# A two-layer transformer on one core: statistics and deviation one step sooner, expert-slot scatters one step later, normalised rows in three buffers

## The chip, the cores and the metric

One core of a Trainium2 chip runs the whole program in one launch. The metric is the device time of that launch in microseconds (us), the median of several runs. Five engines work side by side and meet only at semaphores: PE (TensorE, matmul), DVE (VectorE), ACT (ScalarE), POOL (GpSimd) and SP, which only issues transfers. Each engine takes its instructions strictly in the order in which the program lists them.

## The reference, cut to what matters

Input: 32 sequences of 256 tokens with 128 features. Two layers follow, each an attention and a mixture of eight experts, both with adaptive layer norm.

```
h = layernorm(x) * (1 + ca) + sa
x = x + ga * attention(h)      # layer 0: causal, rotary, 16 heads; layer 1: differential, 32 half-heads
h = layernorm(x) * (1 + cb) + sb
x = x + gb * experts(h)        # layer 0: top 2 of 8, gelu; layer 1: top 1 of 8 with capacity N/8, relu
```

`layernorm` is `(x - mean) / sqrt(var + 1e-5)` over the features. Every sequence has its own `sa, ca, ga, sb, cb, gb`.

## The kernel before

`X` (all tokens, 128 partitions by 64 rows of 128) stays on the chip. Four parts run one after the other: the attention of layer 0, its experts (a loop over tiles of 256 rows that were sorted by expert), the attention of layer 1, its experts. The change touches the two attentions, both written by `layer(L)` in each engine's block.

An attention is a software pipeline over the NB = 32 sequences ("batches"). Step `i` works on five batches at once: batch `i+2` is normed and projected (stage `s1`), `i+1` gets its row maxima (`s2`), `i` its scores, exponentials and values (`s3`), `i-1` its output projection (`s4`), and `i-2` its second norm, routing and scatter to the expert slots (`s5`). `stages(i)` tells which of them exist; steps run from -2 to 33, some of them in a hardware loop of three steps a pass (`steps`, `loop_first`, `loop_steps`), so that buffers turn by `ph = i % 3`. Within a step PE, ACT and DVE walk ten slots `s = 0..9`; DVE also has a finer place `k` in a slot, after the k-th maximum (`between(i, ph, s, k)`). POOL and SP have no slots, only an order. That order, written by hand, is the schedule.

The path of a batch through its first norm: DVE takes the statistics of its rows (`stats(b, 0, ...)`, L1228 and L1233), POOL turns them into deviation and shift (`rstd(b, 0, ...)`, four small operations, L1568 to L1577), ACT writes the normalised rows `XN` (`normed`, L727), PE transposes them (L914), ACT scales them to `HT` (L650), PE projects (L920, in layer 0 also the rotary half, L926), DVE (layer 0, L1292) or ACT (layer 1, L655) takes the result out; then it is split into three bf16 parts by ACT and POOL (L675, L1644, L688, and DVE L1306), which SP writes to memory and reads back re-tiled as `KU` and `QS` (L472, L480, L485). From `KU` DVE makes `KM` (L1330). With `QS` and `KM` there PE may begin the maxima of that batch, in slot 0 of the next step (L824 in layer 0, L820 in layer 1), and DVE reduces them (L1348). At the end of a step the maxima are negated (`NM`, L1252, L1256), transposed by PE (L980), written out and read back into `QS` (L441, L444) before the scores (L842) of the next step begin.

The second norm does the same for batch `i-2`: `stats(..., 1, ...)`, `rstd(..., 1, ...)` on POOL, `H2` by ACT (L727), two POOL operations (L1627, L1631), transposes and router on PE, `route` and `place` on DVE, which end in the slot numbers `SIDX` (`place_rows`, L1430 to L1471). POOL then scatters: in layer 0 the rows of `H2` themselves, four indirect transfers of 128 rows a batch (L1695); in layer 1 it first builds `GX` (L1683 to L1688, in the space of `WFC`) and scatters twice. Only then does POOL go on to the next step, which it begins with `rstd(i+2, 0)`. `place_rows` of a batch waits until the scatters of the batch before it have landed (`e_sc`).

Layer 1 begins each batch by adding the result of the experts of layer 0: POOL gathers two rows a token from `ys0` (`gather`, L1705, L1709), ACT and DVE weigh and sum them (`weigh` L722, `combine` L1478, L1483, L1487) into `X`. Only then (`e_x2`) can the statistics of that batch be taken. In step `i` POOL gathers for batch `i+3` after the attention output `AO` (L1659) and ahead of the residual add (L1670, which waits for DVE's `YG`, L1317); ACT weighs in slot 9, DVE combines in slot 9.

## Time and profile before

| | us |
|---|---|
| median of 3 runs (2700.65 to 2710.45) | 2706.49 |
| profiled execution, its own time | 2701.13 |
| its span, first to last instruction | 2699.3 |
| busy: PE, DVE | 2026.5, 1710.9 |
| busy: ACT, POOL | 1366.2, 1313.9 |

Durations below come from the one profiled execution. PE is busy for 75% of the span, but that is a mean over stages with different limits; a stretch of idle time of some engine says more, and what ended it.

### The profile page before, as it was taken

To read this page: it belongs to the slowest core of one execution; us is meant where nothing else is said; L and a number is where in the kernel's file an instruction comes from. 1 tells how busy PE (TensorE), PEld (TensorE's weight loads), DVE (VectorE), ACT (ScalarE), POOL (GpSimd) and SP (SyncE) were. 2 spreads that over 40 slices of the span, in tenths; PEclk is the share of its full clock that TensorE was granted. 3 is DMA by queue.
4 is the path that set the end of the run, shared out by engine and by line. 5 is a ranking of instruction groups with operands and counts; after the bars stand their busy time and mean duration, and the time that the engine had idled before them with its cause. 6 is when DMAs were issued, how large, how long until landed. Compare 5 with 4: busy or idle time off the path is not lost.

```text
span 2699.3 us, 62804 instructions
## 1 busy us (share of the span) xinstructions
PE 2026.5 (75%) x16390; PEld 1284.1 (48%) x16391; DVE 1710.9 (63%) x4514; ACT 1366.2 (51%) x2969; POOL 1313.9 (49%) x1808
## 2 busy tenths in 40 slices
PE   3667777777777739997687788888778887878644
PEld 2445454545454439996244444444444444444322
DVE  3566666666666532221787877887787788788322
ACT  1345454544444414443376666666667666666511
POOL 1144444444444431111255666666566666665646
PEclk6799888988899969998698999999999999999867
DMA  6122222222222123442221222222122222212133
GB/s 177 48 67 66 70 60 75 59 76 59 75 60 75 43 67 123 123 123 74 65 63 48 76 69 61 62 70 74 47 76 69 62 61 70 69 49 56 51 117 126
DMA packets 172297, 199.53 MB, mean 74 GB/s; under 512 B 32158, under 2 KB 135918, under 8 KB 172016
## 3 DMA queue, kind: packets, MB, share of 16 engines
q1 hardware_dynamic: 157680, 165.87, 21.6%
q0 software_dynamic: 14336, 30.50, 3.6%
q8 instruction: 105, 1.72, 0.3%
q14 instruction: 176, 1.44, 0.2%
HBM read 120.11 MB, written 79.27 MB: 74 GB/s over the span
## 4 chain that ended last, share of the span: by engine, by line
PE 34%; issue 20%; POOL 13%; DVE 12%; ACT 9%; DMA 4%; SPq 2%; ACTq 1%; POOLq 1%; DVEq 1%
PE CS L842 5%; PE OB L859 5%; PE CS L1031 5%; PE AB L820 5%; PE AB L1019 3%; ACT PT L706 3%; POOL xs L1695 3%; POOL RSTD L1570 2%; DVE MX L1348 1%; POOL QK L1641 1%; ACT PARTS L688 1%; POOL RES L1644 1%; DVE KM L1330 1%; PE CS L1019 1%; PE MI L920 1%
## 5 line engine op out<-in xcount | busy, mean ns | idle before, releaser
L1348 DVE TENSOR_REDUCE MX<-AB 128x2 f32<-128x512 f32 (+1 forms) x1408 | 934.2, 682 | 361.9 <-PE AB L820 198.5
L706 ACT ACTIVATE PT<-CS 128x512 f32<-128x512 f32 x1408 | 761.3, 600 | 186.5 <-PE CS L842 146.1
L842 PE MATMUL CS<-QS,KM 128*128 128x256 bf16 (+1 forms) x3072 | 552.4, 275 | 60.1 <-ACT PT L706 57.9
L820 PE MATMUL AB<-KM,QS 96*128 96x512 bf16 x1024 | 412.4, 415 | 54.2 <-DVE MX L1348 32.9
L842 PEld LDWEIGHTS CS<-QS,KM 128*128 128x128 bf16 x3072 | 285.5, 104 | 242.3 <-ACT PT L706 101.6
L859 PE MATMUL OB<-PT,VB 128*32 128x256 f32 (+1 forms) x6144 | 391.6, 373 | 0.0
L859 PEld LDWEIGHTS OB<-PT,VB 128*32 128x32 f32 x6144 | 162.9, 110 | 163.0 <-issue 89.8
L1670 POOL TENSOR_TENSOR X<-X,YG 128x256 f32 (+1 forms) x64 | 54.0, 843 | 303.8 <-DVE YG L1317 303.8
L820 PEld LDWEIGHTS AB<-KM,QS 96*128 96x128 bf16 x1024 | 104.2, 102 | 188.8 <-DVE MX L1348 127.5
L713 ACT ACTIVATE TOK<-MI 128x144 f32<-128x144 f32 x192 | 55.9, 291 | 263.0 <-PE MI L883 262.5
L1651 POOL TENSOR_TENSOR RMS<-RMS,NHALF 128x32 f32<-128x32 f32 x32 | 174.3, 5448 | 5.4 <-POOL RMS L1649 5.0
L883 PE MATMUL MI<-CON,OT 128*128 128x128 f32 x768 | 148.3, 326 | 27.3 <-issue 24.1
L1695 POOL DMA_INDIRECT xs<-H,SIDX x128 | 134.2, 1049 | 69.2 <-DVE SIDX L1441 35.1
L1330 DVE TENSOR_SCALAR KM<-KU,CON 128x2048 bf16<-128x2048 bf16 x192 | 144.5, 768 | 35.8 <-DMA KU<-parts_dram 32.5
L1709 POOL DMA_INDIRECT GY<-ys,GIS x128 | 136.9, 1069 | 61.5 <-issue 32.6
L1506 DVE TENSOR_TENSOR OT<-CS,KM 128x256 f32<-128x256 f32 x71 | 30.1, 425 | 207.9 <-PE CS L1031 207.9
L749 ACT ACTIVATE KM<-AB,BFC 128x256 f32<-128x256 f32 x214 | 89.7, 471 | 141.1 <-PE AB L1019 140.5
L1727 POOL COPY KM<-WFC 128x512 f32 x71 | 43.8, 617 | 223.3 <-PE AB L1019 112.4
L824 PE MATMUL AB<-KM,QS 96*128 96x256 bf16 x256 | 73.3, 385 | 103.4 <-DMA QS<-parts_dram 57.8
L735 ACT ACTIVATE OT<-OB 128x512 f32<-128x512 f32 x192 | 115.1, 600 | 59.3 <-PE OB L859 56.1
L883 PEld LDWEIGHTS MI<-CON,OT 128*128 128x128 f32 x768 | 108.4, 166 | 75.0 <-issue 44.1
L727 ACT ACTIVATE XN<-X,NMR,RSTD 128x128 f32 (+1 forms) x128 | 56.1, 485 | 168.9 <-POOL NMR L1577 168.5
(265 smaller groups left out, 3773.1 us busy)
## 6 DMA issues: line engine op xcount, KB each, us to landing
parts_dram<-PARTS SPq DMA_DIRECT2D x192, 128.0 KB, 2.0
QS<-parts_dram SPq DMA_DIRECT2D x384, 64.0 KB
MB<-mod_dram SPq DMA_DIRECT2D x64, 320.0 KB, 3.3
xs<-KM SPq DMA_DIRECT2D x32, 385.0 KB, 3.3
KU<-parts_dram SPq DMA_DIRECT2D x64, 192.0 KB
KM<-xs SPq DMA_DIRECT2D x71, 128.0 KB, 2.1
ys<-OT SPq DMA_DIRECT2D x71, 128.0 KB, 1.7
KU<-parts_dram SPq DMA_DIRECT2D x64, 128.0 KB
```

The lines of the kernel that those rows point to most:

```text
L706: nc.scalar.activation(PT[:, (2 * G + kb) % 4, g0 * w:g1 * w], CS[n % 3][:, :], ACT.Exp).then_inc(e_exp.sem, 1)
L735: nc.scalar.activation(OT[:, 2 * r:2 * r + 2, :].rearrange("p g t -> p (g t)"), OB[:, :], ACT.Copy).then_inc(e_ot.sem, 1)
L820: mm(bank[:, :].rearrange("p (j t) -> p j t", j=2), QS[0:ROWS, o, c, q * P:q * P + P], KM[0:ROWS, o, j:j + 2, c, :], start=True, stop=True ...
L842: x = mm(CS[n % 3][:, g * w:g * w + w], KM[:, o, j, c, kb * P:kb * P + P], QS[:, o, c, T - w:T], start=(g == 0), stop=bool(L), skip_group_ ...
L859: m = mm(OB[32 * g:32 * g + 32, (G % 2) * T + T - w:(G % 2) * T + T], VB[:, o, kb, head, :], PT[:, (2 * G + kb) % 4, g * w:g * w + w], sta ...
L883: m = nc.tensor.transpose(MI[:, P * x:P * x + P], OT[:, 2 * r + x // 2, P * (x % 2):P * (x % 2) + P], IDF)
L1031: m = mm(YB[r % 2][:, D * a:D * a + D], HTT[r % 2][:, FT * k + P * a:FT * k + P * a + P], WPR[k // 2][:, bass.ds((e + k % 2 * NEXP) * D, D ...
L1330: v.tensor_scalar(KM[:, o, j, :, :], KU[:, :, :], CON[:, C_HM + 2 * L + j:C_HM + 2 * L + j + 1], None, ALU.mult).then_inc(e_km.sem, 1)
L1348: v.tensor_reduce(dst, src, AX.X, ALU.max).then_inc(e_amax.sem, 1)
L1651: g.tensor_tensor(RMS[:, :], RMS[:, :], NHALF[:, :], ALU.pow).then_inc(e_rms.sem, 1)
L1695: g.indirect_dma_start(dst[:, :], bass.IndirectOffsetOnAxis(SIDX[:, q, k:k + 1], 0), GX[:, q, :] if L else H2[:, q, :], None, bounds_check ...
L1709: g.indirect_dma_start(GY[:, q, k, :], None, ys0[:, :], bass.IndirectOffsetOnAxis(GIS[:, q, k:k + 1], 0), bounds_check=TILES0 * FT - 1, oo ...
```

## The change

The first norm's statistics and deviation are taken one step sooner: in step `i` for batch `i+3`, DVE in slots 2 and 3 (layer 0) or 4 (layer 1), POOL after its part of `i+2` and `i-1`. ACT's `XN` moves from slot 1 to slot 0. The first batch's are taken ahead of the steps. In layer 1 all that feeds them moves too: the gather is for batch `i+4`, `weigh` goes from slot 9 to slot 1 and `combine` from slot 9 to slot 2, both still for `i+3`; two batches are gathered ahead of the steps, and SP loads the gate row for `i+4`. The scatters to the expert slots move from the end of step `i` (batch `i-2`) to step `i+1`, a sixth stage `s6` for batch `i-3`: in layer 1 all of it at the beginning of the step (`rows_out`), in layer 0 two scatters at the beginning and two after the deviation of `i+3` (`tokens_out`). `H2` is therefore held in three buffers, and there is one step more. The hardware loop begins at step 6 instead of 2 and runs 7 passes instead of 9.

```diff
@@ -166,7 +166,7 @@
         YG = sb("YG", [P, QB, D])
-        H2 = sb("H2", [P, QB, D])
+        H2 = sb("H2", [P, BUFS, QB, D])
         H2T = sb("H2T", [P, T])
@@ -319,7 +319,7 @@
         block = ctx.enter_context(nc.Block())
-        loop_first, loop_steps = 2, (NB - 4) // 3 * 3
+        loop_first, loop_steps = 6, (NB - 9) // 3 * 3
         attn_w = ["Wq", "Wk", "Wv", "Wo"]
@@ -329,15 +329,16 @@
                     step(i + r, (loop_first + r) % 3)
-            for i in range(loop_first + loop_steps, NB + 2):
+            for i in range(loop_first + loop_steps, NB + 3):
                 step(i, i % 3)
...
             if not isinstance(i, int):
-                return True, True, True, True, True
-            return i + 2 < NB, 0 <= i + 1 < NB, 0 <= i < NB, 0 <= i - 1 < NB, 0 <= i - 2 < NB
+                return True, True, True, True, True, True
+            return (i + 2 < NB, 0 <= i + 1 < NB, 0 <= i < NB, 0 <= i - 1 < NB, 0 <= i - 2 < NB,
+                    0 <= i - 3 < NB)
@@ -459,8 +460,8 @@
                                      ).then_inc(c_w, 16)
-                    if s1 and L:
-                        load_gb(i + 3)
+                    if L:
+                        load_gb(i + 4)
                     if s5 and L:
@@ -503,6 +504,7 @@
                     load_gb(0)
+                    load_gb(1)
                 steps(sp, step)
@@ -602,10 +604,10 @@
                         if s == 0 and L == 1 and isinstance(i, int) and i == -2:
-                            weigh(i + 2)
+                            weigh(0)
                         if s4 and s < GROUPS[L] // 4:
@@ -627,8 +629,8 @@
-                    if s1 and s == 1:
...
+                    if s1 and s == 0:
                         b = i + 2
@@ -638,9 +640,9 @@
                         wait(act, e_h2T, L, b - 1)
-                        wait(act, e_gx if L else e_sc, L, b - 1)
+                        wait(act, e_gx if L else e_sc, L, b - 3)
                         for q in range(QB):
-                            normed(H2[:, q, :], b, q, 1).then_inc(e_h1.sem, 1)
+                            normed(H2[:, (ph + 1) % 3, q, :], b, q, 1).then_inc(e_h1.sem, 1)
                     if s1 and s == 1 + L:
@@ -673,7 +675,7 @@
                         nc.scalar.activation(PARTS[:, 0, :], QK[:, :], ACT.Copy).then_inc(e_split.sem, 1)
-                    if s == 9 and L == 1 and (not isinstance(i, int) or i + 3 < NB):
+                    if s == 1 and L == 1 and (not isinstance(i, int) or i + 3 < NB):
                         weigh(i + 3)
@@ -930,7 +932,7 @@
                             for q in range(QB):
-                                m = nc.tensor.transpose(MI[:, P * q:P * q + P], H2[:, q, :], IDF)
+                                m = nc.tensor.transpose(MI[:, P * q:P * q + P], H2[:, (ph + 1) % 3, q, :], IDF)
                             m.then_inc(e_h2T.sem, 1)
@@ -1259,11 +1261,12 @@
-                    if L and s == 9 and (not isinstance(i, int) or i + 3 < NB):
-                        combine(i + 3, k)
-                    if s1 and s == 0 and L <= k < 2 + L:
-                        stats(i + 2, 0, e_x2 if L else None, e_stats, e_aggr, e_xn, k - L)
...
+                    if not isinstance(i, int) or i + 3 < NB:
+                        if L and s == 2:
+                            combine(i + 3, k)
+                        if (s, k) in ((4, 0), (4, 2)) if L else (s, k) in ((2, 2), (3, 2)):
+                            stats(i + 3, 0, e_x2 if L else None, e_stats, e_aggr, e_xn, int((s, k) in ((4, 2), (3, 2))))
                     if s5 and (s, k) in ((0, 3), (1, 2)):
@@ -1490,6 +1493,8 @@
                         combine(0, k)
+                for part in range(2):
+                    stats(0, 0, e_x2 if L else None, e_stats, e_aggr, e_xn, part)
                 steps(dve, step)
@@ -1577,12 +1582,11 @@
-                    if s1:
-
-                        b = i + 2
-                        wait(pool, e_xn, L, b - 1, own=w_pool)
-                        rstd(b, 0, e_aggr, e_veps, e_rstd)
...
+                    if s6 and L:
+                        rows_out(i - 3, ph)
+                    if s6 and L == 0:
+                        tokens_out(i - 3, ph, 0)
                     if s5:
@@ -1624,12 +1628,11 @@
                         wait(pool, e_mb, L, b, own=w_pool)
-                        g.tensor_tensor(H2[:, :, :], H2[:, :, :],
-                                        MB[:, 2, :].unsqueeze(1).to_broadcast([P, QB, D]), ALU.mult
+                        h2 = H2[:, (ph + 1) % 3, :, :]
+                        g.tensor_tensor(h2, h2, MB[:, 2, :].unsqueeze(1).to_broadcast([P, QB, D]), ALU.mult
                                         ).then_inc(e_h1c.sem, 1)
                         wait(pool, e_h1c, L, b, own=w_pool)
-                        g.tensor_tensor(H2[:, :, :], H2[:, :, :],
-                                        MB[:, 3, :].unsqueeze(1).to_broadcast([P, QB, D]), ALU.add
+                        g.tensor_tensor(h2, h2, MB[:, 3, :].unsqueeze(1).to_broadcast([P, QB, D]), ALU.add
                                         ).then_inc(e_h2.sem, 1)
@@ -1660,8 +1663,13 @@
                                         ).then_inc(e_ao.sem, 1)
-                    if s1 and L:
-                        gather(i + 3)
+                    if not isinstance(i, int) or i + 3 < NB:
+                        wait(pool, e_xn, L, i + 2, own=w_pool)
+                        rstd(i + 3, 0, e_aggr, e_veps, e_rstd)
+                    if s6 and L == 0:
+                        tokens_out(i - 3, ph, 1)
+                    if L:
+                        gather(i + 4)
                     if s4:
@@ -1673,29 +1681,34 @@
                                             ).then_inc(e_x1.sem, 1)
-                    if s5:
-                        b = i - 2
-                        if L:
-                            wait(pool, e_gate2, L, b, own=w_pool)
-                            wait(pool, e_sc, L, b - 1, own=w_pool)
-                            wait(pool, e_gb1, L, b, own=w_pool)
...
-                        for q in range(QB):
-                            for k in range(1 if L else 2):
-                                dst = xs1 if L else xs0
-                                g.indirect_dma_start(dst[:, :], bass.IndirectOffsetOnAxis(SIDX[:, q, k:k + 1], 0),
-                                                     GX[:, q, :] if L else H2[:, q, :], None,
-                                                     bounds_check=(NEXP * (CAP if L else REGION)) - 1,
-                                                     oob_is_err=False).then_inc(e_sc.sem, 16)
+
+                def rows_out(b, o):
+
+                    wait(pool, e_gate2, L, b, own=w_pool)
+                    wait(pool, e_sc, L, b - 1, own=w_pool)
+                    wait(pool, e_gb1, L, b, own=w_pool)
+                    gall = GALL[:, bass.ds(b * QB, QB)].unsqueeze(2).to_broadcast([P, QB, D])
+                    g.tensor_copy(GX[:, :, 1 + 2 * D:1 + 3 * D], X[:, bass.ds(b * QB, QB), :]
+                                  ).then_inc(e_gx.sem, 1)
+                    g.tensor_tensor(GX[:, :, 1:1 + D], H2[:, o, :, :], gall, ALU.mult).then_inc(e_gx.sem, 1)
+                    g.tensor_tensor(GX[:, :, 1 + D:1 + 2 * D], GBR[:, 1, :].unsqueeze(1).to_broadcast([P, QB, D]),
+                                    gall, ALU.mult).then_inc(e_gx.sem, 1)
+                    g.tensor_copy(GX[:, :, :].bitcast(I32)[:, :, 0:1],
+                                  TID[:, bass.ds(b * QB, QB)].unsqueeze(2)).then_inc(e_gx.sem, 1)
+                    wait(pool, e_gx, L, b, own=w_pool)
+                    wait(pool, e_slot, L, b, own=w_pool)
+                    for q in range(QB):
+                        g.indirect_dma_start(xs1[:, :], bass.IndirectOffsetOnAxis(SIDX[:, q, 0:1], 0),
+                                             GX[:, q, :], None, bounds_check=NEXP * CAP - 1,
+                                             oob_is_err=False).then_inc(e_sc.sem, 16)
+
+                def tokens_out(b, o, q):
+
+                    wait(pool, e_slot, L, b, own=w_pool)
+                    for k in range(2):
+                        g.indirect_dma_start(xs0[:, :], bass.IndirectOffsetOnAxis(SIDX[:, q, k:k + 1], 0),
+                                             H2[:, o, q, :], None, bounds_check=NEXP * REGION - 1,
+                                             oob_is_err=False).then_inc(e_sc.sem, 16)
@@ -1713,6 +1726,8 @@
                     gather(0)
+                    gather(1)
+                rstd(0, 0, e_aggr, e_veps, e_rstd)
                 steps(pool, step)
```

## Rows read from the trace of the kernel before

**Rows 1.** Waits of PE, 24 steps of layer 1: line, releaser, us in total, times, longest.
```profile
PE CS L842 <- ACT PT L706: 47.6, 48, 2.7
...
PE MI L883 <- issue: 24.1, 8, 3.2
```
**Rows 2.** Waits of ACT in the same stretch.
```profile
ACT XN L727 <- POOL NMR L1577: 45.4, 20, 3.1
```
**Rows 3.** POOL in one step of layer 1: start, duration, operation, idle before and its releaser.
```profile
1943.40 0.24 POOL L1568 TENSOR_SCALAR RSTD<-MV 128x2 f32<-128x2 f32 x1
...
1945.46 0.22 POOL L1568 TENSOR_SCALAR RSTD<-MV 128x2 f32<-128x2 f32 x1
...
1964.22 0.25 POOL L1705 COPY GIS<-GI 128x4 int32 x1
1965.40 1.18 POOL L1709 DMA_INDIRECT GY<-ys,GIS  x1 [0.94 <-POOL GIS L1705]
...
1968.20 1.00 POOL L1709 DMA_INDIRECT GY<-ys,GIS  x1 [0.30 <-issue]
...
1972.75 0.96 POOL L1670 TENSOR_TENSOR X<-X,YG 128x256 f32 x1 [2.20 <-DVE YG L1317]
1977.49 0.40 POOL L1683 COPY WFC<-X 128x256 f32 x1 [3.78 <-DVE GALL L1471]
```
**Rows 4.** PE in a later step of layer 1.
```profile
2018.86 0.38 PE L842 MATMUL CS<-QS,KM 128*128 128x256 bf16 x2
...
2025.50 0.61 PE L842 MATMUL CS<-QS,KM 128*128 128x256 bf16 x2 [2.67 <-ACT PT L706]
```
**Rows 5.** The stretch behind that wait: length, busy PE, PEld, DVE, ACT, POOL, clock, DMA.
```profile
2025.50:2029.60 4.10, 4.10 (x27) 2.06 (x28) 1.38 (x2) 2.95 (x6) 3.02 (x7) 0.61 0.00 0
```
**Rows 6.** First scores to last negated maxima, three steps in turn; columns as before.
```profile
1983.57:2013.40 29.83, 25.69 (x235) 14.05 (x233) 25.73 (x56) 23.62 (x51) 20.64 (x26) 0.99 0.27 73
2018.80:2052.90 34.10, 27.43 (x235) 14.52 (x233) 26.72 (x60) 24.02 (x51) 22.68 (x28) 0.95 0.25 72
2058.90:2090.90 32.00, 27.05 (x235) 14.82 (x233) 26.11 (x58) 23.74 (x50) 22.67 (x28) 0.95 0.28 77
```
**Rows 7.** DVE in one step of layer 1: what the change moves, and one KM copy.
```profile
1939.84 0.47 DVE L1228 BATCH_NORM_STATS2 ST<-X 128x6 f32 x2
...
1968.94 0.75 DVE L1330 TENSOR_SCALAR KM<-KU,CON 128x2048 bf16<-128x2048 bf16 x1
...
1974.82 0.61 DVE L1478 SCALAR_TENSOR_TENSOR GC<-GY,WALL,GC 128x128 f32<-128x128 f32 x2
...
1977.04 0.43 DVE L1483 TENSOR_TENSOR GC<-GC,GBR 128x256 f32<-128x256 f32 x1
1977.62 0.55 DVE L1487 TENSOR_TENSOR X<-X,GC 128x256 f32 x1 [0.16 <-DVE GC L1483]
```
**Rows 8.** Waits of DVE in the shortest of the three steps, its beginning included.
```profile
DVE MX L1348 <- PE AB L820: 6.7, 8, 3.0
```
**Rows 9.** SP's read of the maxima back into QS, ahead of the scores of 2018.86.
```profile
2016.51 0.27 SPq L444 DMA_DIRECT2D QS<-max_dram  x1
```
**Rows 10.** Waits of PE, 25 steps of layer 0.
```profile
PE MI L914 <- ACT XN L727: 25.5, 22, 1.7
```
**Rows 11.** The chain of waits through one step of layer 0: start, us, what.
```profile
590.44 1.17 POOL RES L1644
...
598.53 0.72 DVE POS L1430
```
**Rows 12.** DVE in layer 0, where the rotary half comes out.
```profile
613.83 0.48 DVE L1292 SCALAR_TENSOR_TENSOR RES<-MI,BQK,SINS 128x256 f32<-128x256 f32 x1 [0.20 <-PE MI L926]
```
**Rows 13.** Issues of layer 0's scatters: queue, count, median us from issue to landing.
```profile
xs<-H,SIDX POOLq DMA_INDIRECT x128, 2.3
```
**Rows 14.** ACT's copy of the transposed maxima, once a step: layer 0, then layer 1.
```profile
L693 ACT ACTIVATE MTS<-MI x25: 373/373/374, 218.5 to 869.9; 32x256 bf16<-32x256 bf16 x25
...
L693 ACT ACTIVATE MTS<-MI x25: 361/377/378, 1502.3 to 2442.8; 64x256 bf16<-64x256 bf16 x25
```

More of the change, by code:

```diff
@@ L434, in step @@
                 def step(i, ph):
-                    s1, s2, s3, s4, s5 = stages(i)
+                    s1, s2, s3, s4, s5, s6 = stages(i)
                     if s3:
@@ L604, in step @@
                 def step(i, ph):
-                    s1, s2, s3, s4, s5 = stages(i)
+                    s1, s2, s3, s4, s5, s6 = stages(i)
                     for s in range(SLOTS):
                         if s == 0 and L == 1 and isinstance(i, int) and i == -2:
-                            weigh(i + 2)
+                            weigh(0)
                         if s4 and s < GROUPS[L] // 4:
@@ L628, in chores @@
                 def chores(i, ph, s):
-                    s1, s2, s3, s4, s5 = stages(i)
-                    if s1 and s == 1:
+                    s1, s2, s3, s4, s5, s6 = stages(i)
+                    if s1 and s == 0:
                         b = i + 2
@@ L865, in step @@
                 def step(i, ph):
-                    s1, s2, s3, s4, s5 = stages(i)
+                    s1, s2, s3, s4, s5, s6 = stages(i)
                     free = [(e_mts, i, None) if not isinstance(i, int) or 0 <= i < NB else
@@ L1235, in step @@
                 def step(i, ph):
-                    s1, s2, s3, s4, s5 = stages(i)
+                    s1, s2, s3, s4, s5, s6 = stages(i)
                     if L == 0 and isinstance(i, int) and i == 1:
@@ L1260, in between @@
                 def between(i, ph, s, k):
-                    s1, s2, s3, s4, s5 = stages(i)
-                    if L and s == 9 and (not isinstance(i, int) or i + 3 < NB):
-                        combine(i + 3, k)
-                    if s1 and s == 0 and L <= k < 2 + L:
-                        stats(i + 2, 0, e_x2 if L else None, e_stats, e_aggr, e_xn, k - L)
+                    s1, s2, s3, s4, s5, s6 = stages(i)
+                    if not isinstance(i, int) or i + 3 < NB:
[3 more added lines that the diff above has]
+                            stats(i + 3, 0, e_x2 if L else None, e_stats, e_aggr, e_xn, int((s, k) in ((4, 2), (3, 2))))
                     if s5 and (s, k) in ((0, 3), (1, 2)):
@@ L1579, in step @@
                 def step(i, ph):
-                    s1, s2, s3, s4, s5 = stages(i)
-                    if s1:
-                        b = i + 2
-                        wait(pool, e_xn, L, b - 1, own=w_pool)
-                        rstd(b, 0, e_aggr, e_veps, e_rstd)
+                    s1, s2, s3, s4, s5, s6 = stages(i)
+                    if s6 and L:
+                        rows_out(i - 3, ph)
+                    if s6 and L == 0:
+                        tokens_out(i - 3, ph, 0)
                     if s5:
@@ L1675, in step @@
                                             ).then_inc(e_x1.sem, 1)
-                    if s5:
-                        b = i - 2
-                        if L:
-                            wait(pool, e_gate2, L, b, own=w_pool)
-                            wait(pool, e_sc, L, b - 1, own=w_pool)
-                            wait(pool, e_gb1, L, b, own=w_pool)
-                            gall = GALL[:, bass.ds(b * QB, QB)].unsqueeze(2).to_broadcast([P, QB, D])
-                            g.tensor_copy(GX[:, :, 1 + 2 * D:1 + 3 * D], X[:, bass.ds(b * QB, QB), :]
-                                          ).then_inc(e_gx.sem, 1)
-                            g.tensor_tensor(GX[:, :, 1:1 + D], H2[:, :, :], gall, ALU.mult).then_inc(e_gx.sem, 1)
-                            g.tensor_tensor(GX[:, :, 1 + D:1 + 2 * D], GBR[:, 1, :].unsqueeze(1).to_broadcast([P, QB, D]),
-                                            gall, ALU.mult).then_inc(e_gx.sem, 1)
-                            g.tensor_copy(GX[:, :, :].bitcast(I32)[:, :, 0:1],
-                                          TID[:, bass.ds(b * QB, QB)].unsqueeze(2)).then_inc(e_gx.sem, 1)
-                            wait(pool, e_gx, L, b, own=w_pool)
-                        wait(pool, e_slot, L, b, own=w_pool)
-                        for q in range(QB):
-                            for k in range(1 if L else 2):
-                                dst = xs1 if L else xs0
-                                g.indirect_dma_start(dst[:, :], bass.IndirectOffsetOnAxis(SIDX[:, q, k:k + 1], 0),
-                                                     GX[:, q, :] if L else H2[:, q, :], None,
-                                                     bounds_check=(NEXP * (CAP if L else REGION)) - 1,
-                                                     oob_is_err=False).then_inc(e_sc.sem, 16)
```

## Prediction

> **What bounds the kernel now.** I read the page first, for the chain that ended last: it names POOL's scatters and deviation beside PE, though POOL is the least busy engine. Then, for each attention, the waits of each engine, because a share over the span mixes stages; then one step in order of time; then three steps side by side.
>
> A step of layer 1 takes (2442.8 - 1502.3) / 24 = 39.2 us, one of layer 0 (869.9 - 218.5) / 24 = 27.1 us [rows 14]. In layer 1 PE's largest wait is for ACT's exponentials, 47.6 us in 24 steps, up to 2.7 us at once; ACT in turn waits 45.4 us in its order for `NMR` before `XN` [rows 1, 2]. The step shows why: POOL scatters until 1943.4, only then begins the deviation, and takes 2.06 us for it, to 1945.46 [rows 3]. ACT stands in front of `XN` with the exponentials of the first group behind it, so PE, which began the scores at 2018.86, stops until 2025.50, 2.67 us idle [rows 4]. The stretch behind the stop runs at a mean granted clock of 0.61, that is mostly at 1.2 GHz, although PE is busy all through it [rows 5]. So one late `XN` costs its wait and half speed after it.
>
> How much that is, three neighbouring steps tell. From the first scores to the last negated maxima they take 29.83, 34.10 and 32.00 us, at clocks of 0.99, 0.95 and 0.95; PE, DVE and ACT do the same operations but for a few at the edges [rows 6]. In the first one PE came late out of the loop's jump (such waits are 24.1 us in 8 [rows 1]), POOL had time to finish, and `XN` was hardly late. It is an experiment made by the kernel itself: this is a step with its `XN` nearly on time.
>
> In layer 0 the same wait is smaller: PE waits for `XN` 25.5 us in 25 steps, 1.0 us each [rows 10].
>
> **The change part by part, layer 1.** (a) `rstd` leaves the place between scatters and `XN`; `XN` goes to slot 0 and finds its numbers a step old. If every step took the 29.83 us of the short one instead of the mean of the three, 31.98, it would save 2.15 us a step. The rest of the wait in the short step I take as 0.3 us: `weigh` moves to where `XN` stood in ACT's order, so that place is not empty. Bounds: 1.1 us (half of the work that DVE takes over in (c) comes back) to 3.9 (2.15, and of the 29.83 - 25.73 = 4.1 us in which DVE still waits in the short step [rows 6] nearly half).
>
> (b) `combine` leaves slot 9, where DVE had it ahead of the next step's maxima: 0.61 + 0.43 + 0.55 = 1.59 us, and the statistics leave slot 0, 0.47 us and an aggregate [rows 7]. DVE comes to the next step's first maximum some 1.6 us sooner. Little of it counts, for the negated maxima must go out and come back first: SP issues their read at 2016.51 and the scores begin at 2018.86 [rows 9, 4]; a transfer of this kind takes most of these 2.35 us. I take 0.3 us (0 to 0.6).
>
> (c) The same 2.1 us now lie in slots 2 and 4. In the short step DVE waits 6.7 us for PE, 3.0 of them at its beginning [rows 8], so 3.7 us of room are left where the work goes. I cost it at nothing; if that cover is gone it costs up to 2.1 us a step (rival B).
>
> (d) On POOL `rstd` now stands between `AO` and the gather, and the gather is for one batch later. Gather and its copy take from 1964.22 to 1970.55, where POOL then waits 2.20 us for `YG` before the residual add, and 3.78 us for `GALL` before `GX` [rows 3]. So 2.06 us go into 5.98 us of idle time, ahead of operations that wait for DVE anyway; the total of POOL's work is unchanged. Cost nothing; if both covers were gone, 2.06. `GX` and its scatters keep their place (end of a step or beginning of the next is the same point of the order), but no `XN` stands behind them. SP's `load_gb` now waits for a `combine` of the same step; behind it stand `keep_x` and the transfers of the parts, but SP has by then waited for `H2` of a later slot. Nothing.
>
> (e) Loop: 7 passes instead of 9, so two jumps fewer, 24.1 / 8 = 3.0 us each: 6 us (0 to 6) [rows 1].
>
> (f) Start: a second gather now stands ahead of the first deviation on POOL, 1964.22 to 1970.55 = 6.3 us [rows 3], part of it made good as the second batch is then early. Loss 4 us (0 to 6).
>
> Some 28 steps are full ones: 28 x (2.15 + 0.3 + 0.3) = 77 us.
>
> **Layer 0.** (g) Without the wait for `XN` PE's transposes come 1.0 us sooner, and all that hangs on them: projection, split, `KU` and `QS`, both of which gate the next step. But DVE's statistics now stand between the two halves of the rotary operation, 0.47 us, where DVE waited only 0.20 us for PE [rows 12]; net 1.02 - 0.27 = 0.75 us.
>
> (h) The second pair of scatters now follows the new `rstd`, and `place_rows` of the next batch waits for its landing. From the end of POOL's `RES` at 591.61 to `place_rows` at 598.53 there are 6.92 us [rows 11]. Into these go `rstd` with its gap, 2.25; the gap ahead of an indirect transfer, 0.94; one scatter and its gap, 1.3 [rows 3]; and the landing of the second, 2.3 from its issue [rows 13]: 6.79 us. There is nothing to spare, and parts, `KU` and `QS` are moving at that time. Lateness between 0 and one scatter more, 1.2 us; I take 0.25, nearer to the sum. Layer 0 gains 0.5 us a step (-0.4 to 0.75), 28 steps: 14 us. H2's two further buffers cost nothing; they let ACT run ahead.
>
> **Sum.** 77 + 6 - 4 + 14 = 93 us off the profiled run's own 2701.1: 2608. The median of the runs is 5.4 us (0.2%) above that run; I leave the forecast at 2608. From the bounds: most, 28 x (3.9 + 0.1) + 6 + 21 = 139, 2562; least, 28 x 1.1 + 0 - 6 + 7 = 32, 2669.
>
> **Rivals.** *Forecast* (45%): 2590 to 2630. *More* (10%): PE stays at full clock from the start of each step, DVE's early arrival counts: 2562 to 2590.
>
> *B, DVE becomes the bound of layer 1* (18%): the 2.1 us in slots 2 and 4 hold up the maxima, whose three banks gate PE. For it: DVE is busy 25.73 of 29.83 us in the short step [rows 6], the nearest to PE's 25.69. Against: the 3.7 us of room. Half of it unabsorbed takes 28 x 1.05 = 29 us: 2637; all of it 59: 2667.
>
> *C, POOL late* (8%): gather, add and `GX` fall 2 us later against a step that is shorter by 2.7; POOL's idle time shrinks from 5.98 to some 1.2 us, and anything more is paid, say 1 us a step: 2636. A gather that lay over a whole `KM` copy of DVE (1968.94, 0.75 us) took 1.00 us, and one that met none 1.18 [rows 7, 3], which speaks against more. The Trainium skill, SBUF — State Buffer, "Who interferes with whom", says that a DVE operation in a two-port mode, which `tensor_scalar` can enter, blocks GpSimd fully and starves the descriptors of its transfers; DVE makes three more such copies in the step, and by that rule the later gathers would meet them: an estimate of 3 x 0.75 = 2.2 us a step on POOL, where by the row nothing is added.
>
> *D, layer 0 gains nothing or loses* (10%): (h) is late by 0.75 to 1.2 us: 2622 to 2633.
>
> *E, slower* (4%): `combine` in slot 2 waits for `weigh`, which waits for PE's last transposes of `OT` through ACT's `TOK`; DVE then stands in the middle of the maxima, and PE, out of banks, cannot send those transposes on. Each us costs 28; it decides from 3.3 us a step, all that layer 1 and 0 gain. Against: `weigh` stands in ACT's order where `XN` stood, and will not come later than that did. At 3.6 us a step: 2608 + 28 x 3.6 = 2709, so slower than now's 2701.
>
> *F, no change* (5%): `XN` on time, but the step then ends at the same `KM` or maxima, within 0.3% (8 us, about what a measurement of this kernel can tell).
>
> Eight in ten: 2562 to 2662; above it lie the worst of B, F and E, below it the best of More. Faster by over 0.3%: 0.91; within: 0.05; slower: 0.04.
>
> **What would show it.** Right: no wait of ACT for `NMR` ahead of `XN`; PE's 2.67 us stop gone and the stretch behind it at a clock of 0.9 or more; steps of layer 1 near 36.4 us without the jump's share, of layer 0 near 26.6; idle before `GX` well under 3.78. (c) is wrong if PE waits for maxima in slots 2 to 4; (h) if `POS` (L1430) waits for `xs`; (f) if the first `XN` of layer 1 is more than 6 us late. The whole is wrong if another wait of about 2 us stands in each step of layer 1.

## The result, and the profile after

The changed kernel took 2565.74 us (median of four runs, 2564.19 to 2574.72), the kernel before 2703.57 us on the same chip (2693.1 to 2710.45). The ratio is 0.950, with a 95% interval of 0.946 to 0.954: faster by 138 us. The profiled execution took 2564.2 us, its span 2562.4.

First, how long a step is now. ACT copies the transposed maxima once a step; the rows give count, durations and the first and last start, in layer 0 and in layer 1:

```profile
L695 ACT ACTIVATE MTS<-MI x32: 368/372/373, 79.3 to 874.7; 32x256 bf16<-32x256 bf16 x32
L695 ACT ACTIVATE MTS<-MI x32: 377/377/378, 1274.6 to 2370.7; 64x256 bf16<-64x256 bf16 x32
```

Over all 32 copies a step of layer 0 is (874.7 - 79.3) / 31 = 25.66 us and one of layer 1 (2370.7 - 1274.6) / 31 = 35.36. Over the same 32 copies the trace of before gives 84.9 to 918.1 and 1322.4 to 2511.9, so 26.88 and 38.37 us ([rows 14] are a part of them). The steps thus give 37.8 us in layer 0 and 93.4 in layer 1. The rest of the 136.9 us between the two spans lies at the edges: 5.6 us less before layer 0's first copy, 8.2 less between its last copy and its last scatter, 5.1 more before layer 1's first `XN`, and under 5 in pieces of both signs.

Waits of PE in 25 steps of layer 1 (1420 to 2310 us; line, releaser, us in total, times, longest), which answer to [rows 1]:

```profile
PE MI L982 <- DVE NM L1258: 39.5, 25, 2.0
PE MI L965 <- ACT AOT L661: 21.6, 25, 0.9
PE AB L822 <- DVE MX L1351: 19.2, 33, 0.9
PE MI L885 <- issue: 18.0, 6, 3.3
```

The wait of the scores for the exponentials, 47.6 us before, has no row any more. The waits of ACT in the same stretch answer to [rows 2]:

```profile
ACT PT L708 <- PE CS L844: 119.0, 174, 3.5
ACT TOK L715 <- PE MI L885: 52.5, 44, 3.8
```

ACT waits for PE and no longer, in front of `XN`, for POOL. Three neighbouring steps from the first scores to the last negated maxima, and the four microseconds in which the second pair of exponentials falls (length, busy PE, PEld, DVE, ACT, POOL, granted clock, share of the transfers, GB/s), answer to [rows 6] and [rows 5]:

```profile
1737.38:1766.54 29.16, 25.46 (x235) 13.98 (x233) 26.79 (x61) 22.64 (x48) 22.26 (x28) 1.00 0.31 85
1771.79:1801.52 29.73, 25.44 (x235) 13.99 (x233) 27.51 (x62) 22.64 (x48) 22.96 (x28) 1.00 0.29 83
1810.59:1840.52 29.93, 25.80 (x235) 14.20 (x233) 27.34 (x62) 22.78 (x49) 21.12 (x26) 0.99 0.26 70
1775.16:1779.30 4.14, 4.14 (x36) 2.18 (x35) 4.14 (x9) 3.58 (x8) 3.16 (x7) 1.00 0.04 15
```

All three steps now are like the short one of before (29.83 us). PE works through the place of the stop at 2.4 GHz (1.00 of full speed) and does 36 matmuls where it did 27 at 0.61. DVE is busy for 27.2 of 29.6 us, more than any other engine. Over 24 steps this stretch fell from 32.33 to 29.49 us, and the one from there to the next scores from 6.96 to 6.52.

POOL in one step (start, duration, operation, idle before), which answers to [rows 3]:

```profile
1790.08 0.72 POOL L1662 TENSOR_TENSOR AO<-AOU,WSUB 128x256 f32<-128x256 f32 x1 [0.28 <-POOL AOU L1656]
1790.89 0.24 POOL L1573 TENSOR_SCALAR RSTD<-MV 128x2 f32<-128x2 f32 x1
...
1793.93 1.15 POOL L1722 DMA_INDIRECT GY<-ys,GIS  x1 [0.93 <-POOL GIS L1718]
...
1800.63 0.73 POOL L1678 TENSOR_TENSOR X<-X,YG 128x256 f32 x1
1804.26 0.39 POOL L1691 COPY WFC<-X 128x256 f32 x1 [2.91 <-DVE GALL L1474]
```

The deviation stands between `AO` and the gather; the residual add comes with no idle time before it (2.20 us before), and the idle time before `GX` is 2.91 us (3.78 before).

Layer 0: PE's waits of over 10 us (230 to 780 us), and DVE's only wait for scatters (190 to 845 us), which answer to [rows 10] and [rows 11]:

```profile
PE AB L826 <- DVE KM L1333: 34.0, 14, 3.3
PE MI L982 <- DVE NM L1258: 26.7, 21, 1.3
PE MI L965 <- DVE OHS L1389: 26.0, 21, 1.4
PE AB L826 <- DMA QS<-parts_dram: 14.7, 6, 3.0
```

```profile
DVE POS L1433 <- DMA xs<-H,SIDX: 4.0, 8, 1.2
```

The wait for `XN` (25.5 us) is gone here too. Measured from the first matmul of the step, `XN` started at 5.34 us in nearly every step before and starts at 3.03 us in most now; PE's transposes came at 6.30 us on average and come at 5.12.

### The profile page after: what moved, and what is told of

Read it like the earlier page. It is cut to its first block, busy times and chain, and to the rows that moved or that the text cites. A ratio compares the mean times of both kernels' runs of the same rounds, so it can differ in the third digit from the quotient of the medians.

```text
span 2562.4 us, 60447 instructions
## 1 busy us (share of the span) xinstructions
PE 1972.9 (77%) x16313; PEld 1273.8 (50%) x16391; DVE 1711.6 (67%) x4514; ACT 1358.8 (53%) x2969; POOL 1316.8 (51%) x1808
## 4 chain that ended last, share of the span: by engine, by line
PE 37%; DVE 17%; issue 15%; DMA 12%; POOL 8%; SPq 5%; ACT 5%; DVEq 1%; POOLq 0%; ACTq 0%
PE OB L861 6%; DVE MX L1351 6%; PE AB L822 5%; PE CS L844 5%; PE CS L1033 5%; PE AB L1021 4%; DMA max_dram<-MTS 3%; DMA parts_dram<-PARTS 3%; DMA QS<-max_dram 2%; SPq L486 2%; PE MI L885 2%; PE AB L826 2%; DVE KM L1333 2%; POOL QK L1644 2%; SPq L481 1%
## 5 line engine op out<-in xcount | busy, mean ns | idle before, releaser
L844 PE MATMUL CS<-QS,KM 128*128 128x256 bf16 (+1 forms) x3072 | 538.5, 270 | 8.9 <-issue 3.7
L822 PE MATMUL AB<-KM,QS 96*128 96x512 bf16 x1024 | 397.5, 404 | 54.4 <-DVE MX L1351 24.6
L861 PE MATMUL OB<-PT,VB 128*32 128x256 f32 (+1 forms) x6144 | 385.8, 369 | 6.6 <-ACT PT L708 0.4
L1573 POOL TENSOR_SCALAR RSTD<-MV 128x2 f32<-128x2 f32 x128 | 29.7, 232 | 253.7 <-DVE MV L1235 248.2
L1033 PEld LDWEIGHTS CS<-KM 128*128 128x128 f32 x1136 | 137.8, 192 | 4.0 <-issue 0.4
```

Source lines behind the costliest of these rows:

```text
L822: mm(bank[:, :].rearrange("p (j t) -> p j t", j=2), QS[0:ROWS, o, c, q * P:q * P + P], KM[0:ROWS, o, j:j + 2, c, :], start=True, stop=True ...
L844: x = mm(CS[n % 3][:, g * w:g * w + w], KM[:, o, j, c, kb * P:kb * P + P], QS[:, o, c, T - w:T], start=(g == 0), stop=bool(L), skip_group_ ...
L861: m = mm(OB[32 * g:32 * g + 32, (G % 2) * T + T - w:(G % 2) * T + T], VB[:, o, kb, head, :], PT[:, (2 * G + kb) % 4, g * w:g * w + w], sta ...
L1033: m = mm(YB[r % 2][:, D * a:D * a + D], HTT[r % 2][:, FT * k + P * a:FT * k + P * a + P], WPR[k // 2][:, bass.ds((e + k % 2 * NEXP) * D, D ...
```

## The experiments

Each was timed beside the kernel before; ratios are to it, with 95% intervals. Lines in the rows are those of each kernel.

**The stop alone put back** (on the changed kernel):

```
  # ACT, chores(i, ph, s), ahead of weigh(i + 3)
+ if s == 1 and L == 1 and s1:
+     for n in range(5):
+         nc.scalar.activation(WFC[:, 512 * n:512 * n + 512], CON[:, C_COS:C_COS + 512], ACT.Copy)
```

> The changed kernel with five copies of 128x512 on ACT, some 2.7 us, in slot 1 of layer 1 where XN stood before; POOL's and DVE's order stay as changed; the copies' results are not used. Theory 1, ACT's stop ahead of the first exponentials and PE's slow clock behind it are what layer 1 paid: the steps of layer 1 go back by 2.3 to 2.8 us each, 2630 to 2646 us, PE again waits over 1.5 us for the exponentials and the stretch behind runs at a clock near 0.6. Rival, the gain came from POOL's and DVE's queues being freed, and a stop of ACT alone is made up for within the step: under 1 us a step, 2566 to 2594 us.

2672.34 us, 0.9877 (0.9843 to 0.9911). PE's wait for the exponentials over 1440 to 2330 us, and PE in one step, with the window behind the stop and the whole of that step from scores to negated maxima:

```profile
PE CS L847 <- ACT PT L711: 64.4, 46, 2.9
```

```profile
1828.89 0.39 PE L825 MATMUL AB<-KM,QS 96*128 96x512 bf16 x1
1832.16 0.61 PE L847 MATMUL CS<-QS,KM 128*128 128x256 bf16 x2 [2.88 <-ACT PT L711]
```

```profile
1832.16:1836.05 3.89, 3.89 (x26) 1.95 (x27) 2.81 (x5) 2.94 (x6) 2.17 (x4) 0.59 0.00 0
1826.37:1860.08 33.71, 26.82 (x235) 14.69 (x233) 28.23 (x62) 25.33 (x53) 22.86 (x28) 0.95 0.25 73
```

The picture of [rows 4, 5] is back, with POOL and DVE in the changed order: a stop of 2.88 us, then a clock of 0.59. Steps of layer 1 take 38.66 us, 3.30 more, for 64.4 us of wait in 23 steps, 2.8 us each. Theory 1's mechanism holds; its price was too low (2630 to 2646 us), as a microsecond of PE's stop costs 1.2 us of step. Before, 47.6 / 24 = 2.0 us of wait went with 3.0 us of step: 2.4 of these by that rate. The time from the negated maxima to the next scores, which the stop leaves alone, gives 0.4 more; where the last 0.2 come from is not shown.

**The scatters back** (on the changed kernel): at the end of step `i`, for batch `i - 2`, the statistics and deviation staying early.

```
- if s6 and L: rows_out(i - 3, ph)                  # start of the step
- if s6 and L == 0: tokens_out(i - 3, ph, 0), and behind rstd tokens_out(i - 3, ph, 1)
+ if s5 and L: rows_out(i - 2, (ph + 1) % 3)         # end of the step
+ if s5 and L == 0: tokens_out(i - 2, (ph + 1) % 3, 0), tokens_out(i - 2, (ph + 1) % 3, 1)
```

> The changed kernel with the scatters back at the end of step i for batch i-2 (both layers, layer 0 all four in one piece); statistics and deviation stay one step sooner. Theory: no XN stands behind the scatters any more, wherever they are, so steps of both layers stay as in the changed kernel; only the drain of layer 0 gets its 8 us back, as four scatters stand again ahead of the second deviation: 2566 to 2578. Rival (the later scatters carry a good part): 2600 or more.

2568.38 us, 0.9503 (0.9481 to 0.9525): the same as the changed kernel. Steps take 25.54 and 35.31 us. In layer 0 the way from the last copy of the maxima to the last scatter is 64.3 us again (56.9 changed, 65.1 before), and the steps of the two layers are 3.6 and 1.6 us shorter in all. With the statistics early, the scatters' place carries nothing.

**The scatters alone** (on the kernel before, seven passes of the loop, `H2` still in one buffer):

```
- if s5: scatter batch i - 2                         # end of step i
+ if s6: scatter batch i - 3                         # step i, behind rstd(i + 2, 0)
```

> The kernel before, 7 passes, with only the scatters moved behind the first deviation of the next step. Theory: in layer 1 DVE's aggregate ends some 2.4 us before POOL got to it, so XN comes 2.4 of its 3 us sooner, but the second deviation and the chain to AO come 3 us later: between nothing and half of layer 1's gain, 2640 to 2700; layer 0 as before, since the aggregate itself comes as late as the scatters end. Rival (the scatters' place is the change): within 20 us of 2566.

2879.94 us, 1.0635 (1.0603 to 1.0667), slower by 176 us, far from both numbers. Waits of POOL and PE in layer 0 (260 to 950 us):

```profile
POOL X L1693 <- DVE YG L1317: 190.0, 21, 10.5
POOL RSTD L1568 <- DVE MV L1233: 120.3, 21, 6.2
```

```profile
PE MI L933 <- POOL H L1654: 69.6, 22, 3.7
```

With nothing ahead of it, the deviation waits 5.7 us a step for DVE's aggregate, which comes late, and all scatters, the second deviation and `H2` stand behind that wait on POOL; PE waits 3.2 us a step for `H2`. A queue that began with work that was ready now begins with a wait. The single buffer is not what holds `H2` in layer 0: the last scatter had landed 0.95 us before `H2` was begun, the second deviation ended 0.2 us before it. In the changed kernel the first deviation's numbers are a step old when POOL comes to it, so no scatter stands behind a wait for them. POOL still waits there, 131.4 us in 25 steps of layer 0, but for the second norm's aggregate, which its next work needs in any case.

**`XN` late again in layer 0** (on the changed kernel), first by eight copies, then by fourteen:

```
  # ACT, slot 0, ahead of XN
+ if L == 0:
+     for d in [GY[:, n // 2, n % 2, :] for n in range(4)] + [GC[:, n, :] for n in range(2)] + [GBR[:, n, :] for n in range(2)]:
+         nc.scalar.activation(d, CON[:, 0:D], ACT.Copy)
```

> The changed kernel with eight copies of 128x128 on ACT, some 2.2 us, ahead of XN in slot 0 of layer 0: XN is late again by about as much as the deviation made it late before, and all else stays as changed; the copies' results are not used. Theory 1, the whole gain of layer 0's steps comes from XN on time: 1.1 to 1.5 us a step come back, 2597 to 2610 us. Rival, a part of it comes from DVE's and POOL's changed order: 0 to 0.7 us a step, 2566 to 2586 us.

> The changed kernel with fourteen copies on ACT (twelve of 128x64, two of 128x128) ahead of XN in slot 0 of layer 0. The run with eight copies made XN 1.5 us late, not the 2.3 us that it was late in the kernel before (5.34 against 3.03 us from the step's first matmul), and cost 0.4 us a step; this one is to make it 2.2 to 2.5 us late. The copies' results are not used. Theory 1, XN's lateness is all of the gain in layer 0's steps, and its first 1.5 us are mostly hidden by PE's own work: steps of 26.8 to 27.2 us, 2598 to 2612 us in all. Rival, the rest came from POOL's and DVE's changed order: steps of 26.1 to 26.5 us, 2580 to 2592 us.

The first: 2581.39 us, 0.954 (0.9512 to 0.9569); the second: 2594.96 us, 0.9602 (0.9579 to 0.9625). Copies of the maxima in the two runs, and PE's wait for `XN` in the second (242 to 805 us):

```profile
L699 ACT ACTIVATE MTS<-MI x32: 362/373/374, 82.6 to 889.0; 32x256 bf16<-32x256 bf16 x32
```

```profile
L701 ACT ACTIVATE MTS<-MI x32: 367/372/373, 81.5 to 904.7; 32x256 bf16<-32x256 bf16 x32
```

```profile
PE MI L922 <- ACT XN L735: 12.3, 14, 1.6
```

`XN` starts at 4.56 us of about half of the steps in the first, at 5.11 us of most in the second, so 1.5 and 2.1 us late. The transposes come at 5.43 and 5.96 us, 0.31 and 0.84 later; the steps take 26.01 and 26.55 us, 0.35 and 0.89 longer. A microsecond by which the transposes are late costs some 1.1 us of step in both. The kernel before had them 1.18 us later, worth 1.25 by this rate, and its steps are 1.22 us longer. So the transposes' time can account for all of layer 0's gain per step, and nothing need be left for the order of DVE and POOL. By the numbers forecast, though, the first run falls to the rival and the second between the two theories. The first is weak evidence besides: in the three other runs whose layer 0 is as changed (the stop above, more and less DVE work in layer 1 below) its steps take 25.75 to 25.86 us, so that 0.35 us is little more than the spread between executions. The second, 0.7 us above those, carries the reading.

**More DVE work in layer 0** (on the changed kernel), ahead of each early statistics:

```
+ if L == 0 and (s, k) in ((2, 2), (3, 2)):
+     v.tensor_reduce(DUM[:, 7 * s - 14:7 * s - 7], CON[:, 0:448].rearrange("p (a b) -> p a b", b=64), AX.X, ALU.add)
```

> The changed kernel with one more DVE reduction of 128x448, some 0.5 us, ahead of each of the two places of layer 0's early statistics (between the halves of the rotary operation); the results are not used. Theory 1, the statistics cost nothing there because DVE waits for PE at that place by more than the trace of before showed: within 0.2 us a step, 2560 to 2572 us. Rival, DVE is on the path there and the statistics' 0.47 us were paid for by another gain: 0.5 to 1 us a step, 2580 to 2595 us.

2587.04 us, 0.9575 (0.9547 to 0.9603). The two reductions take 0.61 us each, and the steps 26.34 us, 0.68 longer: the rival, DVE is on the path there. From the transposes to the last of the three parts it is 11.40 us, against 10.80 in the changed kernel and 10.76 before.

**More DVE work in layer 1, and less** (one product behind each part of the combine on the changed kernel; the combine on 16 of 128 columns on both kernels):

```
  if L and s == 2:
      combine(i + 3, k)
+     v.tensor_tensor(WFC[:, 512 * k:512 * k + 448], CON[:, C_COS:C_COS + 448], CON[:, 0:448], ALU.mult)
```

```
- v.tensor_tensor(GC[:, :, :], GC[:, :, :], GBR[:, 0, :]...
+ v.tensor_tensor(GC[:, :, 0:16], GC[:, :, 0:16], GBR[:, 0, 0:16]...     # and likewise L1481, L1490
```

> The changed kernel with four more DVE products of 128x448 in slot 2 of layer 1, one behind each part of the combine, some 2.2 us a step; their results are not used. Theory 1, DVE still has room there and takes them up as it took up the moved combine: 0 to 0.6 us a step, 2566 to 2583 us. Rival, DVE is by now the bound of layer 1: 1.4 to 2.2 us a step, 2605 to 2628 us.

> The changed kernel, with the combine's three operations of DVE in slot 2 of layer 1 done on 16 of 128 columns only, some 1.6 us a step less; so X gets only an eighth of the experts' rows. Theory 1, with the deviation out of the way DVE sets the step from the scores to the negated maxima, so that the moved combine, though put where DVE had idle time before, is paid for in full: 1.0 to 1.9 us a step less, 2512 to 2538 us. Rival, as the prediction had it, the combine lies in idle time of DVE: 2555 to 2568 us.

> The kernel before with the same three operations on 16 of 128 columns, in slot 9 where they stood. It says what the combine cost at its old place. Theory 1, as the prediction had it, the negated maxima and their way through memory set the step there and little of it counts, 0.3 us a step: 2688 to 2700 us. Rival, DVE's 1.6 us stand on the path at slot 9 too: 2650 to 2668 us.

More: 2642.96 us, 0.9779 (0.975 to 0.9808). Less, after: 2570.64 us, 0.9515 (0.9477 to 0.9552). Less, before: 2700.69 us, 0.9987 (0.9969 to 1.0005). Waits of PE with more work (1426 to 2276 us), and one step of it as a window:

```profile
PE AB L822 <- DVE MX L1352: 44.5, 34, 2.2
```

```profile
1692.32:1724.73 32.41, 27.09 (x235) 14.75 (x233) 29.43 (x65) 23.00 (x48) 24.09 (x28) 0.95 0.26 76
```

Less of the combine gains nothing at either place (0.9 and 0.8 us of DVE's work a step were taken away, not all of it), which bears out the prediction's (c). But 2.1 us more of DVE's work (743.9 against 697.2 us busy in 22 steps) lengthen the step by 2.3 us, from 35.36 to 37.68, more than even the rival had: PE waits for banks, up to 2.2 us at once, and its mean clock in the step shown is 0.95, against 0.99 to 1.00 in the three of the changed kernel. The room lies between 0 and 2.1 us. What sets the 29.5 us from scores to negated maxima is not settled: taking 0.9 us of DVE's work away (29.9 against 50.0 us of combine in 22 steps) did not shorten them.

**The loop.** The kernel before with seven passes instead of nine; the changed kernel and the kernel before with both attentions written out:

```
- loop_first, loop_steps = 2, (NB - 4) // 3 * 3
+ loop_first, loop_steps = 6, (NB - 9) // 3 * 3      # the kernel before, seven passes
```

```
- for i in range(-2, loop_first): ...                # and the loop, and the rest
+ for i in range(-2, NB + 3): step(i, i % 3)         # NB + 2 in the kernel before
```

> The kernel before with nothing but the loop's bounds of the change (7 passes from step 6 instead of 9 from step 2). Theory (the gain of 138 us is the first norm's early statistics and deviation; the loop's share is two jumps of some 3 us in each layer): 2704 less 6 to 12, so 2692 to 2698. Rival (the straight-line steps are where much of the gain lies, as layer 0's unrolled steps of the changed kernel take 22.7 us against 26.2 in its loop): 2650 or less.

> The changed kernel with both attentions written out straight, without the hardware loop. Theory (a jump costs PE some 3 us in a step, and it is now on the path since nothing else of the step is late): 6 jumps in each layer, 25 us in layer 1 and 15 to 20 in layer 0: 2522 to 2530. Rival (a jump is covered by other waits, or straight code has a fetch cost of its own): 2555 to 2580.

> The kernel before with both attentions written out, no loop. Written out, the changed kernel was 80 us faster, yet two passes fewer in each layer gave the kernel before nothing. Theory 1, a jump costs the same in both kernels and the change's gain does not depend on it: 2615 to 2640 us. Rival, in the kernel before the jumps are covered by the late deviation, so that it gains little written out, and the change is worth more without the loop than with it: 2680 to 2703 us.

Seven passes: 2703.04 us, 0.9993 (0.9979 to 1.0008), so nothing. The changed kernel written out: 2486.28 us, 0.9194 (0.9175 to 0.9214), 79 us below the changed kernel, more than either theory had, and the fastest version of this study. The kernel before written out: 2665.15 us, 0.9875 (0.9841 to 0.991), 37 us, between the two theories. The changed kernel over both layers' steps, with the loop and without:

```profile
79.30:874.70 795.40, 605.14 (x5355) 410.55 (x5433) 552.01 (x1632) 379.72 (x821) 382.55 (x582) 0.89 0.25 69
1274.60:2370.70 1096.10, 933.53 (x8273) 514.99 (x8277) 962.44 (x2336) 776.70 (x1681) 716.53 (x928) 0.97 0.24 68
```

```profile
82.60:829.90 747.30, 583.55 (x5348) 402.14 (x5429) 551.93 (x1632) 376.93 (x821) 384.47 (x582) 0.92 0.27 74
1230.20:2296.80 1066.60, 921.05 (x8273) 501.87 (x8277) 959.39 (x2337) 777.22 (x1682) 724.70 (x928) 0.99 0.25 69
```

Written out, layer 1's steps give 30 us in both kernels; layer 0's give 48 us in the changed kernel and 17 in the one before (84.1 to 900.7 us, 816.6 against 833.2). In layer 0 the late deviation and the jumps covered each other in part (written out, the kernel before waits 1.8 us a step for `XN`, with the loop 1.0), and without the loop the change is worth some 180 us instead of 138.

So seven passes can be worth nothing in the kernel before and something in the changed one. The changed kernel's own steps tell how much: the copies of the maxima that bound steps 2 to 5, which the new bounds take out of the loop (five copies, four steps), and those that bound the 21 steps that stay in it, in layer 0 and then in layer 1.

```profile
L695 ACT ACTIVATE MTS<-MI x5: 372/372/373, 130.7 to 225.8; 32x256 bf16<-32x256 bf16 x5
L695 ACT ACTIVATE MTS<-MI x22: 372/372/373, 225.8 to 777.0; 32x256 bf16<-32x256 bf16 x22
L695 ACT ACTIVATE MTS<-MI x5: 377/377/377, 1337.8 to 1477.3; 64x256 bf16<-64x256 bf16 x5
L695 ACT ACTIVATE MTS<-MI x22: 377/377/378, 1477.3 to 2238.3; 64x256 bf16<-64x256 bf16 x22
```

A step of layer 0 takes 23.8 us outside the loop and 26.25 in it, one of layer 1 34.9 and 36.2. With steps 27 and 28, which left the loop too, the six are 1.9 and 1.6 us shorter than the looped ones; in the kernel before, where they stood in the loop, the same six are 0.0 and 0.5 us shorter. That puts some 18 us of the change down to the loop's bounds; the same differences in the other runs with a layer as changed go down to 1.3 and 1.1 us, which gives 11. It is an estimate: the changed kernel with nine passes was not run.

## Why the prediction was right, and where it was off

The forecast was 2608 us; the result lies 42 us below it, 4 us inside the lower end of the range. The two ends added up in the prediction do not take its own bounds: with (b)'s 0.6 us the most would be 153 us (2548), with layer 0's -0.4 us the least 14 (2687).

- **The mechanism, (a) in layer 1: right.** `XN` on time takes the stop and the slow stretch away. Forecast 2.15 + 0.3 us from scores to negated maxima, measured 2.84; with (b), forecast 0.3 and measured 0.44, the steps gave 93.4 us where 77 were forecast, some 3 to 6 of them by the loop's bounds. That (b)'s part comes from the combine is not shown: with 0.8 us less of it in slot 9 of the kernel before, the time from negated maxima to scores stayed at 6.89 us (6.96). Reading the short step of [rows 6] as a step without the late `XN` was nearly exact: 29.83 against 29.49 us. Its mean over the rows was taken from three steps, 31.98; over 24 steps it is 32.33.
- **(c), the moved DVE work free: right as far as the run with less of it shows, but the room was overstated.** 3.7 us were said to be there, of which 2.1 were used; 2.1 us more should then have cost 0.5 a step and cost 2.3. Idle time that is spread over many short waits was not room of its full length here. The combine also became dearer where it went (last section). Rival B did not come about, but the next DVE operation put there would bring it.
- **(d), POOL: right.** The 2.06 us went into the idle time before the residual add. The sign given for it, idle time before `GX` well under 3.78 us, was a poor one: it is 79.5 / 25 = 3.2 us by the waits, as `GALL` waits for DVE and not for POOL.
- **(e), two passes fewer, 6 us: the wrong size.** The same two passes taken from the kernel before changed nothing; in the changed kernel the traces put them at 11 to 18 us, two thirds of it in layer 0, for which the sum had none. The 24.1 us in eight waits are those behind the jumps; what a pass costs is not read from them, as the two kernels written out show.
- **(f), the start of layer 1: right.** Forecast 4 us lost, measured 5.1: `XN` comes 7.7 us after the first batch's sum, 2.6 before.
- **(g) and (h), layer 0: the term that was mis-sized.** 0.5 us a step was forecast and 1.22 measured, 37.8 us instead of 14. In the 21 steps that are in the loop in both kernels the gain is 0.88 (27.13 to 26.25); the six that left it gave 2.83 each (27.16 to 24.33), which is in part (e)'s. The transposes came 1.18 us sooner, close to the 1.02 used. The two deductions did not appear: 0.27 for the statistics (transposes to parts 10.80 us, 10.76 before), and 0.25 for late scatters, although DVE does wait for them, 4.0 us in 25 steps, 0.16 a step. That lateness came as (h) had worked it out, and is off the path: with the scatters put back the steps differ by 0.12 us. Why the statistics cost nothing while reductions at their place cost 0.68 us for 1.2 stays open.
- **Not in the sum at all:** the edges. The drain of layer 0 is 8.2 us shorter, since only two scatters and not four stand ahead of POOL's work in it; but with the scatters back, where this is lost again, the total differs by nothing that can be told. Layer 0's first copy comes 5.6 us sooner, 2.1 of them before the first `XN`; but of the six other kernels made from the changed one that put no copies ahead of it, five start that `XN` at 42.6 us or later (43.1 before), so those 2.1 us are no steady gain.
- **Rivals.** C: the gathers took 1.12 us on average (98.2 us in 88), 1.07 before, and POOL's waits moved, not its work; no step shows that it was lengthened by it. E: no step shows DVE waiting for `weigh` between maxima. D and F did not occur. More came nearest: the result lies outside the forecast's own 2590 to 2630 and inside its 2562 to 2590, and PE does stay at full clock through layer 1's step. Its other condition, that DVE's early arrival counts, no run shows.

## What to carry to other kernels

A late input costs a matmul engine its wait and, in this kernel, a stretch near half clock behind it (0.59 to 0.61); where neighbouring steps differ in whether it is late, the short one says what a fix is worth. Take a result a step old before moving work behind the engine that waits for it: the same scatters, moved without the early statistics, made the kernel 6% slower. Idle time in many small pieces is not room of its full length; put twice the work there once, before counting on it. What a loop's jumps cost can show only when nothing else is late: measure it in the kernel after the change, not in the one before.

## What was not expected of the hardware

An operation of DVE was held back by one of POOL. The combine's product by `GBR` took 0.425 us (424 to 426 ns in 24 steps) in slot 9; in slot 2 it takes 938 ns on average. DVE and POOL in one step of the changed kernel, and then in two steps with the combine on 16 columns:

```profile
1777.65 0.95 DVE L1486 TENSOR_TENSOR GC<-GC,GBR 128x256 f32<-128x256 f32 x1
```

```profile
1777.26 1.07 POOL L1613 TENSOR_TENSOR TN<-TOK,RSL 128x512 f32<-128x512 f32 x1 [0.27 <-POOL RSL L1610]
1778.60 0.86 POOL L1620 TENSOR_TENSOR AOU<-TN 128x128 f32<-128x128 f32 x2 [0.27 <-POOL TN L1613]
```

```profile
1778.31 0.84 DVE L1486 TENSOR_TENSOR GC<-GC,GBR 128x32 f32<-128x32 f32 x1
...
1816.67 0.18 DVE L1486 TENSOR_TENSOR GC<-GC,GBR 128x32 f32<-128x32 f32 x1
```

```profile
1778.03 1.08 POOL L1613 TENSOR_TENSOR TN<-TOK,RSL 128x512 f32<-128x512 f32 x1 [0.27 <-POOL RSL L1610]
...
1816.67 1.11 POOL L1613 TENSOR_TENSOR TN<-TOK,RSL 128x512 f32<-128x512 f32 x1 [0.34 <-POOL RSL L1610]
```

Where POOL's `TN` began first, DVE's product ends only after it, by 0.27 us at 128x256 and 0.04 us at 128x32, however short its own work; where the two began together it takes 0.18 us. The combine thus costs DVE 50.0 / 22 = 2.27 us a step instead of 38.5 / 24 = 1.60. The Trainium skill, SBUF — State Buffer, "Who interferes with whom", says that a DVE instruction with two inputs in SBUF contends with a GpSimd instruction that reads SBUF, and that the order of issue decides who blocks; these rows agree (`TN` itself: 1.08 us before, 1.09 after). The rule that the prediction weighed from that section, POOL blocked by DVE's two-port copies, shows at POOL's residual add: it takes 0.72 to 0.75 us where no `KM` copy of DVE runs beside it and 0.96 to 1.16 where one does, 28 times in the kernel before and 20 in the changed one, and in all 48 it ends 0.58 us after the copy. The add of 1972.75 in [rows 3] (0.96 us) met this one:

```profile
1972.39 0.74 DVE L1330 TENSOR_SCALAR KM<-KU,CON 128x2048 bf16<-128x2048 bf16 x1
```

The prediction held a gather of [rows 3] against the rule, as lying over a whole copy; it ran from 1968.20 to 1969.20 and shared only 0.26 us with the copy of 1968.94. What the late adds cost a step was not measured.

The jumps cost more than their waits: PE's waits for an issue at the head of layer 1's step were 18.0 us in six, and writing the steps out gave 30 us there and 48 in layer 0. The Trainium skill, Runtime: NRT & Kernel Launch, "Instruction fetch mechanics", says that a taken branch breaks the sequential prefetch and that kernels therefore prefer to be written out; the time agrees. How the rest divides between the jump, PE's clock (0.89 to 0.92 in layer 0, 0.97 to 0.99 in layer 1) and other differences was not separated.
